# Reordering the engines' instruction queues in the pipelined first stage of a four-layer Flamingo block

### Which function is being tuned?

```python
def L0_xattn(key, value, query):            # (16, 128, 1024); key = value = ctx
    sim = softmax(einsum('ncs,nds->ncd', key, query) * 128 ** -0.5, axis=1)
    return einsum('ncd,nds->ncs', sim, value)

def L0_ffn(x):                              # quantised SwiGLU, 1024 -> 512 -> 1024
    qg, sg = dynamic_quant(x.astype(bf16), inv_gate)
    qu, su = dynamic_quant(x.astype(bf16), inv_up)
    inter = silu(quant_gemm(qg, sg, w_gate)) * quant_gemm(qu, su, w_up)
    qi, si = dynamic_quant(clip(inter, -10, 10).astype(bf16), inv_inter)
    return quant_gemm(qi, si, w_down)

def L1_xattn(x, cond):                      # 8 heads, sliding window of 16
    q, k, v = Wq @ x + bq, Wk @ cond + bk, Wv @ cond + bv
    attn = softmax(q . windows(k) * 16 ** -0.5)
    return Wo @ (attn . windows(v)) + bo

def L1_ffn(h):                              # squared-relu MLP plus expert branch
    shared = relu(h @ up_w) ** 2 @ down_w
    routed = ((h @ fc1_w) @ expert_w * sum(top2(h @ gate_w))) @ fc2_w
    return layernorm(shared + routed) * ln_gamma + ln_beta

x = x + tanh(g_xattn[0]) * L0_xattn(ctx, ctx, layernorm(x))
x = x + tanh(g_ffn[0])   * L0_ffn(layernorm(x))
x = x + tanh(g_xattn[1]) * L1_xattn(layernorm(x), ctx)
x = x + tanh(g_ffn[1])   * L1_ffn(x)
```

### What was edited?

On POOL, the scalar mean of the next tile's layer norm (`mean_a`) goes ahead of the addition into `x2`; the low masks go ahead of `deviation_a`; the high masks are made in the same step as the low ones, for tile d, where they were made in the next step. On ACT, the sum over the next tile's x (`sum_a`) goes ahead of the copy of the transposed gate input, and the copy of the transposed up input goes behind the k copy and the square. On DVE, the division of unit 2 goes behind `gact` and `uact`. On PE, the scores of unit 0 go behind the values of the previous tile's unit 3 and the windows of unit 0. No instruction is added or dropped.

```diff
@@ -446,27 +446,25 @@
                             if b:
                                 pool.wait_ge(S["qx_ready"], b * 2 - 1 + n)
                             pool.tensor_tensor(xs[n][:], xb[:], inv[:], ALU.mult).then_inc(S["xs_ready"], 1)
-                    if C:
-                        if c:
-                            pool.wait_ge(S["s_done"], c * UNITS)
-                        pool.wait_ge(S["kz0_ready"], H4 * (c + 1))
-                        masks(KH, UP, "kz1_ready")
+                    if i + 1 < T:
+                        mean_a(i + 1)
                     if DD:
                         pool.wait_ge(S["y_read"], d + 1)
                         pool.tensor_tensor(x2[p][:], x2[p][:], x1[p][:], ALU.add).then_inc(S["x2_ready"], 1)
-                    if i + 1 < T:
-                        mean_a(i + 1)
-                    if DD:
                         rstd("c", 2, d)
-                    if i + 1 < T:
-                        deviation_a(i + 1)
-                    if DD:
                         pool.wait_ge(S["k_copied"], d + 1)
                         if d == 0:
                             pool.wait_ge(product_stored, 16 * KL)
                         if C:
                             pool.wait_ge(S["s_done"], c * UNITS + 3)
                         masks(0, KH, "kz0_ready")
+                    if i + 1 < T:
+                        deviation_a(i + 1)
+                    if DD:
+                        if C:
+                            pool.wait_ge(S["s_done"], c * UNITS + UNITS)
+                        pool.wait_ge(S["kz0_ready"], H4 * (d + 1))
+                        masks(KH, UP, "kz1_ready")
                     if B:
                         pool.wait_ge(S["gact_ready"], b + 1)
                         pool.wait_ge(S["gu_read"], b + 1)
@@ -590,12 +588,10 @@
                         round_up(b, 1)
                     if C:
                         exponential(c, 2)
-                    if B:
-                        copy_q(b, 0)
                     if i + 1 < T:
                         sum_a(i + 1)
                     if B:
-                        copy_q(b, 1)
+                        copy_q(b, 0)
                     if DD:
                         act.wait_ge(S["k_done"], d + 1)
                         if d:
@@ -604,6 +600,8 @@
                             .then_inc(S["k_copied"], 1)
                     if i + 1 < T:
                         square_a(i + 1)
+                    if B:
+                        copy_q(b, 1)
                     if E:
                         act.wait_ge(S["x3_ready"], e + 1)
                         act.dma_start(x3_dram[e], x3o[:]).then_inc(S["x3_stored"], 16)
@@ -778,8 +776,6 @@
                         dve.tensor_tensor(x1[p][:], big1[:], xin[p][:], ALU.add).then_inc(S["x1_ready"], 1)
                         dve.wait_ge(S["x1_ready"], a + 1)
                         moments(x1[p], a, 1, "b")
-                    if C:
-                        divide(c, 2)
                     if B:
                         dve.wait_ge(S["gate_done"], b + 1)
                         dve.scalar_tensor_tensor(gact[:], big0[:, 0:I0], small_b[:, 2:3], wsg[:], ALU.mult,
@@ -788,6 +784,7 @@
                         dve.scalar_tensor_tensor(uact[:], big0[:, I0:2 * I0], small_b[:, 3:4], wsu[:],
                                                  ALU.mult, ALU.mult).then_inc(S["gu_read"], 1)
                     if C:
+                        divide(c, 2)
                         turn_probs(c, 3)
                     if B:
                         dve.wait_ge(S["tanh_done"], b + 1)
@@ -888,12 +885,11 @@
 
                 def step(i, p, turn):
                     (a, b, d, c, e), (A, B, DD, C, E) = tiles_of(i)
-                    if C:
-                        scores(c, 0)
                     if E:
                         values(e, 3)
                     if C:
                         windows(c, 0)
+                        scores(c, 0)
                     if A:
                         pe.wait_ge(S["xn_ready"], a + 1)
                         take("big0")
```

### What does the profiler show before the change?

How to read it: one execution, slowest core, us unless ns; L and a number is a source line. 1 busy time by engine, 2 the same in 40 slices (tenths; PEclk the granted TensorE clock), 3 DMA queues, 4 the chain that set the end, 5 groups by cost and what they waited for, 6 DMA issues and landing times. The chain is left out here.

```text
span 1517.4 us, 33258 instructions
## 1 busy us (share of the span) xinstructions
PE 1392.7 (92%) x14386; PEld 930.5 (61%) x14386; DVE 748.9 (49%) x1342; ACT 563.6 (37%) x823; POOL 335.9 (22%) x434
## 2 busy tenths in 40 slices
PE   6568999999999877499999999999999999999997
PEld 3335655566665544276676676667766766766764
DVE  1358999999999985554522411411411411422203
ACT  0367677676776652255211121112112111111110
POOL 2335545555455442122100000000000000000000
PEclk9789999999999998699999999999999999999999
DMA  9433444454444352376220010100200200200100
GB/s 345 160 108 100 130 137 133 122 160 131 138 132 124 95 155 61 100 224 222 96 84 1 15 70 1 57 28 1 84 1 1 84 1 1 84 1 1 56 1 29
DMA packets 77658, 131.87 MB, mean 87 GB/s; under 512 B 10696, under 2 KB 44232, under 8 KB 77512
## 3 DMA queue, kind: packets, MB, share of 16 engines
q1 hardware_dynamic: 71824, 116.52, 24.0%
q10 hardware_dynamic: 5688, 13.22, 2.3%
HBM read 93.01 MB, written 18.87 MB: 74 GB/s over the span
## 5 line engine op out<-in xcount | busy, mean ns | idle before, releaser
L1224 DVE TENSOR_TENSOR hT<-h,hT 128x512 bf16<-128x512 f32 x80 | 56.0, 701 | 460.3 <-ACT hT L1150 459.5
L1391 PE MATMUL yb<-down_hi,hT 128*128 128x512 bf16 x1024 | 238.8, 379 | 0.0
L1171 ACT ACTIVATE h<-ub 128x512 f32<-128x512 f32 x64 | 38.2, 597 | 421.2 <-PE ub L1372 421.2
L1391 PEld LDWEIGHTS yb<-down_hi,hT 128*128 128x128 bf16 x1024 | 100.2, 98 | 110.9
L1372 PE MATMUL ub<-xT_hi,up_hi 128*128 128x256 bf16 x1024 | 132.7, 273 | 1.0 <-DVE h L1289 1.0
L1372 PE MATMUL ub<-xT_hi,up_lo 128*128 128x256 bf16 x1024 | 132.7, 273 | 0.0
L1372 PE MATMUL ub<-xT_lo,up_hi 128*128 128x256 bf16 x1024 | 132.7, 273 | 0.0
L1391 PE MATMUL yb<-down_lo,hT 128*128 128x512 bf16 x512 | 120.9, 379 | 0.0
L1372 PEld LDWEIGHTS ub<-xT_hi,up_hi 128*128 128x128 bf16 x1024 | 100.1, 98 | 18.0 <-issue 1.3
L1372 PEld LDWEIGHTS ub<-xT_lo,up_hi 128*128 128x128 bf16 x1024 | 100.2, 98 | 11.6
L1372 PEld LDWEIGHTS ub<-xT_hi,up_lo 128*128 128x128 bf16 x1024 | 100.2, 98 | 11.6
(11 more groups left out here) (213 smaller groups left out, 2534.4 us busy)
## 6 DMA issues: line engine op xcount, KB each, us to landing
vbd<-vT SPq DMA_DIRECT2D x224, 68.0 KB
x_tiles<-in_x SPq DMA_DIRECT2D x16, 512.0 KB, 5.4
ctxa<-in_ctx SPq DMA_DIRECT2D x16, 512.0 KB, 7.0
ctxT<-in_ctx_t SPq DMA_DIRECT2D x16, 512.0 KB, 4.0
ctxc<-in_ctx SPq DMA_DIRECT2D x16, 512.0 KB, 3.7
cmix<-in_ctx_mix SPq DMA_DIRECT2D x32, 256.0 KB, 3.9
x_scratch<-x3o ACTq DMA_DIRECT2D x16, 512.0 KB, 4.1
x_tiles<-x_scratch SPq DMA_DIRECT2D x16, 512.0 KB, 5.6
```

The source lines that it names most:

```text
L1171: act.activation(h32[b][:], ub[:, b, :], ACT.Relu).then_inc(S["relu_done"], 1)
L1224: dve.tensor_tensor(half_[:, 1, :], h32[b][:], half_[:, 0, :], ALU.subtract).then_inc(S["hid_lo"], 1)
L1391: ins = pe.matmul(yb[:, r, HALF * h:HALF * h + HALF], hT[n % 2][:, xa, k, P * r:P * r + P], w[wa][:, k0 + k, HALF * h:HALF * h + HALF], st ...
```

### What were the times without the change?

| what | value |
|---|---|
| time, median of 3 runs | 1519.2 us (1517.03 to 1520.47) |
| time of the profiled execution | 1519.2 us |
| span of the profiled execution | 1517.4 us |
| 400 to 450 us, busy | PE 47.83, DVE 47.13, ACT 34.89, POOL 24.81 us of 50 |
| 700 us to the end (817 us), busy | PE 808.02, DVE 219.39 us; second stage |
| the q projection's copy (L626) | 16, from 113.9 to 593.2 us, 1097 ns each |
| one step from 250 us on, ACT | k copy (L603) 1.11, square of x (L496) 1.15 + 0.20, copy of q (L542) 1.00 us |
| the same step, PE | windows of unit 3 start at 264.21, gate product at 266.37, up product at 268.11 us (1.89 us) |
| the same step, DVE | gact (L785) starts at 270.61, uact (L788) at 271.24 us |
| the same step, POOL | one half of the masks (L435) 2.76, product with uact (L473) 1.27 us |

### What did the forecast say?

DVE was taken to bound the first stage's steady part; 1.8 us late resumption and 0.8 us at uact were put at 2.5 us a step over 13 steps, 33 us, taken as 28: 1547 us, range 1530 to 1560.

### What happened to the run time?

The kernel now needs 1.7% more time.

The changed kernel takes 1544.55 us (median of 4 runs, 1542.85 to 1546.66) against 1518.41 us for the kernel before (again 4 runs, 1517.03 to 1520.47): ratio 1.0172, 95% interval 1.0152 to 1.0192. It is slower by 26 us, or 1.7%. The profiled execution's span grew from 1517.4 to 1541.6 us, by 24.2.

What follows compares the result with a forecast made beforehand.

Steps and rivals of the forecast that it cites:

- What bounds the stage: First stage, steady part: DVE bounds, working 47.13 of 50 us; filling PE's 1.3 us q-copy wait is worth little.
- The mean ahead of the addition into x2: On POOL, the addition waits behind the mean for ACT's sum, so DVE resumes 1.8 us later a step.
- POOL's product with uact: DVE's wait for POOL: the division covers the product, but masks and deviation precede it; some 0.65 us stays.
- The late copy on ACT: ACT's up copy starts near 265.8 instead of 263.13; products follow about 2.7 us later, DVE loses 0.8 us more at uact.
- The sum: First stage: 2.5 us a step over 13 steps, 33 us, taken as 28 since some later waits may overlap.
- The way to the other side: ACT's sum comes early, DVE's 0.65 us wait goes, PE's filled wait shortens steps: 0.6 us x 13, 1511 us; faster 0.09.

### Why was the prediction right, and which of its terms were off?

The forecast was 1547 us, within 1530 to 1560; 1544.55 us were measured. The main cause is the one it named: on POOL a scalar mean that waits for ACT went ahead of the addition that DVE waits for. That move alone, made in the kernel before, cost 33 us.

- **What bounds the stage.** It was said that DVE sets the step and that PE's wait for the q copy costs nothing. That held. In the profile before, PE was as busy as DVE (47.83 and 47.13 of 50 us), so busy time alone did not decide it. After the change PE no longer waits for q, and the kernel is slower. With POOL's and ACT's orders restored, putting PE's old order back brought that wait back, 1.2 us a step, and took the time from 1518.4 to 1515.9 us.

- **The mean ahead of the addition into x2.** It was said that POOL's addition would stand behind a mean that needs ACT's sum, so that DVE would resume 1.8 us later. That is the main cause of the slowdown: DVE's wait there went from 0.52 to 2.18 us a step, 1.66 us more. Made alone in the kernel before, this move took 1550.9 us, 33 us more than the kernel before. In the whole change ACT's earlier sum gives some of it back: it began 1.67 us after the start of DVE's multiplication (273.40 against 271.73) and 2.58 us after it with the mean moved alone (272.87 against 270.29), and the wait is 2.2 us instead of 3.0. By the Trainium skill ("PSUM — Partial Sum Buffer", Engine vs sequencer instructions) the queues of ScalarE, VectorE and GpSimd are strictly first in, first out, and the trace agrees: the addition was free to start at 273.00 us and started at 274.75, 0.14 us behind the start of the mean.

- **POOL's product with uact.** It was said that the division on DVE would cover the product but that the masks would eat the gain, leaving the old wait of 0.65 us. The mechanism held, the size did not. POOL made the high masks until 286.94 us, and DVE, which had got through uact, division and transpose without a wait, stood idle for 1.22 us. With the high masks alone put back into the next step, this wait vanished and the kernel took 1534.2 us, 10 us less.

- **The late copy on ACT.** It was said that uact, DVE's multiplication of the up product, would wait 0.8 us for an up product 2.7 us late. This term was mis-sized: in the trace after there is no such wait. From DVE's multiplication of the down product to the start of the up copy it took 3.86 us before (259.27 to 263.13) and 5.74 us after (271.73 to 277.47), so 1.9 us more and not 2.7. ACT had summed and copied a little earlier than reckoned, and its instructions follow each other about 0.1 us closer than their durations added up say. The up product thus ended at 284.33, with gact at 284.35. The limit was real but lay hidden exactly behind the others. With the mean and the high masks both put back, the kernel still took 1533.4 us: DVE waited 0.4 us a step for the gate product and 1.0 us for the up product. With ACT's sum and up copy put back too, it took 1518.4 us, the time of the kernel before. Those two were not parted; with only POOL's order restored, PE waited up to 0.5 us for the gate copy, which stands behind the sum, and 1.3 us for the up copy.

- **The sum.** 2.5 us a step was reckoned (its terms, 1.8 and 0.8, add up to 2.6) and 28 us in all forecast, cut from 33 because later waits might overlap; 2.10 us a step and 26 us in all were measured. DVE's two grown waits make 1.66 + 0.57 = 2.23 us a step. 0.20 us a step came back, because one DVE instruction (the rounding of qi) ran 0.41 instead of 0.61 us once the high masks no longer coincided with it. That makes 2.03 of the 2.10 us. So the first term was nearly right (1.8 reckoned, 1.66 measured), while two others were off in opposite directions: 0.8 us for the up product that did not come, and 0.57 us for POOL's product that was put at nothing. That the loss came within 2 us of the forecast is partly luck.

- **The way to the other side.** A gain was thinkable if the sum came early enough and the waits of DVE and PE shortened. The sum came at 274.53 us, 1.53 us after the addition could have started. The mean still came last, so DVE's wait grew.

So the loss has two layers. The visible one is on POOL, the mean ahead of x2 and the high masks ahead of the product. Under it lies ACT's changed order, by PE's waits most of it the late copy of the up input, which would have held DVE up almost as long: taking either or both parts of the first away returned only 9 to 11 us of the 26, and putting ACT's order back as well the other 15. ACT's order was not put back by itself.

### What carries over to other kernels?

In an engine's queue that is worked off in order, look at what the moved instruction waits for, not at how long it takes: a scalar product of 0.19 us ahead of an addition held up the engine that sets the step by 1.7 us more. Filling the wait of PE, which does not set the step here, gained nothing. And when undoing a suspected cause returns only part of the loss, look in that run's waits for what has taken its place: here two limits hid one behind the other, and their prices did not add up.

### What did the runs show of the hardware?

DVE's rounding of qi (a 128x512 tensor_scalar from float32 to bf16, SBUF to SBUF) does not take a fixed time. The timelines of DVE and POOL: first the kernel after, where no masks are near; then the kernel before; then the kernel with POOL's mean and masks and ACT's order put back; last the kernel with only POOL's mean and masks put back.

```profile
258.81 2.16 POOL L448 TENSOR_TENSOR xsu<-xb,inv_up_or_beta 128x1024 f32<-128x1024 bf16 x1
...
261.45 0.41 DVE L724 TENSOR_SCALAR qi<-xsi 128x512 bf16<-128x512 f32 x1
```

```profile
248.43 2.87 POOL L435 TENSOR_SCALAR kz<-kp,headmask 128x512 f32<-128x512 f32 x4
248.80 0.62 DVE L726 TENSOR_SCALAR qi<-xsi 128x512 bf16<-128x512 f32 x1
```

```profile
218.28 2.87 POOL L435 TENSOR_SCALAR kz<-kp,headmask 128x512 f32<-128x512 f32 x4
...
218.99 0.94 DVE L725 TENSOR_SCALAR qi<-xsi 128x512 bf16<-128x512 f32 x1
```

```profile
254.70 2.92 POOL L435 TENSOR_SCALAR kz<-kp,headmask 128x512 f32<-128x512 f32 x4
...
255.32 0.41 DVE L725 TENSOR_SCALAR qi<-xsi 128x512 bf16<-128x512 f32 x1
```

A mask took 0.69 to 0.71 us with nothing of this kind beside it. In the second and third fence the rounding took 0.62 and 0.94 us instead of 0.41. It ends 0.2 to 0.3 us behind the end of a mask: 249.42 against 249.13 (first mask, 248.43 + 0.70), 219.93 against 219.66 (second mask, 218.95 + 0.71). Overlap alone does not stretch it, though: in the last fence it began 0.62 us into the masks, when the first was nearly over, and took 0.41 us, while the second mask, begun at 255.37, took 0.92 us instead of 0.69. In the second and third fence both engines pay: the mask begun at 249.10 and the one begun at 219.61 took 0.87 us each. In the kernel with PE's order put back as well, the rounding began 0.05 to 0.08 us behind the first mask in twelve steps; it took 0.89 to 0.91 us in ten of them and 0.41 us in two, and in one of these two, at 315.54 us, the first mask took 0.95 us. By the Trainium skill ("SBUF — State Buffer", Who interferes with whom) a tensor_scalar of DVE can enter a mode with two ports and then contends with GpSimd for a shared pair, which one of them holds for a whole instruction. The traces agree with that, but no run separates the two engines' parts. The lost time appears as a longer duration and not as idle time, so the view of waits does not show it. Of the 8 us that this last kernel was reckoned to gain on the kernel before, it gained 2.2; the longer rounding, about 0.2 us a step on average or 3 us in all, is part of the difference.
